# First 16 message tiles gathered from x during the setup and normalised in place by VectorE

**Profile.** One profiled execution on the slowest core, in us unless ns is written; L12 is line 12 of the kernel. 1 busy time (PEld: TensorE's weight loads), 2 busy tenths in 40 slices (PEclk: granted clock), 3 DMA queues, 4 the chain that ended last, 5 costly groups with the idle time before them and its releaser, 6 DMA issues. The chain is left out here.

```text
span 4230.4 us, 41991 instructions
## 1 busy us (share of the span) xinstructions
PE 2267.0 (54%) x6940; PEld 1196.1 (28%) x6940; DVE 2704.2 (64%) x4190; ACT 1722.0 (41%) x1956; POOL 3151.6 (74%) x3324
## 2 busy tenths in 40 slices
PE   4777777767777777676623333333333333333345
PEld 2434344434434444343611111111111111111123
DVE  6545544545554554454547778777787778877896
ACT  2222222222222222222225556655565556655572
POOL 5777777777777777777777777777777777777775
PEclk8656666666666566666556666665666656656666
DMA  5454454455445445444124444444444444444452
GB/s 180 153 171 161 148 174 163 149 164 173 148 159 178 148 156 181 149 155 148 55 82 157 153 169 170 160 153 157 169 164 160 146 169 169 160 157 152 162 179 85
DMA packets 194922, 654.37 MB, mean 155 GB/s; under 512 B 72994, under 2 KB 78169, under 8 KB 180188
## 3 DMA queue, kind: packets, MB, share of 16 engines
q10 hardware_dynamic: 69641, 476.37, 30.2%
q0 software_dynamic: 106080, 162.38, 15.6%
q1 hardware_dynamic: 18931, 12.95, 1.0%
HBM read 379.26 MB, written 272.16 MB: 154 GB/s over the span
## 5 line engine op out<-in xcount | busy, mean ns | idle before, releaser
L405 POOL DMA_INDIRECT h_src<-h_tab,sources x1582 | 1502.1, 950 | 507.1 <-issue 472.7
L956 POOL DMA_INDIRECT fetched<-tab,sources x1575 | 1488.6, 945 | 480.4 <-issue 480.1
L1256 PE MATMUL zb_ps<-fetched,ident 128*128 128x496 f32 (+7 forms) x440 | 407.9, 1018 | 1021.8 <-DMA fetched<-tab,sources 1021.8
L439 PE MATMUL hw<-w_twice,soft 128*128 128x128 f32 x1612 | 525.4, 425 | 548.2 <-DVE msg L630 544.2
L606 DVE TENSOR_SCALAR zc<-z,b1h 128x512 f32<-128x512 f32 x248 | 161.3, 650 | 862.5 <-PE z L424 860.8
L439 PEld LDWEIGHTS hw<-w_twice,soft 128*128 128x128 f32 x1612 | 381.5, 292 | 921.8 <-issue 894.0
L509 ACT ACTIVATE lg<-zc 128x512 f32<-128x512 f32 x248 | 136.3, 550 | 1203.7 <-DVE zc L606 1070.0
L1121 DVE TENSOR_TENSOR_SCAN units<-mask,zb_ps 128x512 f32<-128x512 f32 (+7 forms) x220 | 255.7, 1162 | 402.4 <-PE zb_ps L1256 386.5
L441 PE MATMUL hw<-w_twice,edge 128*128 128x128 f32 x1612 | 469.5, 390 | 0.0
L1249 PE MATMUL zb_ps<-units,ident 128*128 128x496 f32 (+7 forms) x440 | 314.1, 807 | 244.3 <-DVE pw_ps L1125 238.8
L998 ACT ACTIVATE wt<-wt 128x496 f32<-128x496 f32 (+7 forms) x220 | 131.2, 596 | 766.3 <-DVE wt L1124 761.5
(11 more groups left out here) (221 smaller groups left out, 3359.1 us busy)
## 6 DMA issues: line engine op xcount, KB each, us to landing
rbf<-in_rbf_t ACTq DMA_DIRECT2D x61, 1664.0 KB
s<-rows ACTq DMA_DIRECT2D x48, 1984.0 KB, 7.0
h_src<-h_tab SPq DMA_DIRECT2D x3840, 0.2 KB
fetched<-tab SPq DMA_DIRECT2D x3712, 0.5 KB
edge<-in_ef_t ACTq DMA_DIRECT2D x61, 832.0 KB, 7.6
s<-rows ACTq DMA_DIRECT2D x61, 832.0 KB, 4.6
v<-zeros ACTq DMA_DIRECT2D x61, 832.0 KB
vin<-v ACTq DMA_DIRECT2D x48, 992.0 KB
```

The costliest lines, as they stand in the source:

```text
L405: nc.gpsimd.indirect_dma_start(g[k % 2][:, t, :], None, d.h1_tab, bass.IndirectOffsetOnAxis(m.sources[:, edge_at:edge_at + 1], 0)).then_in ...
L439: nc.tensor.matmul(out[:, at:at + P], soft[k % 2][:, col:col + P], m.w2_twice[:, :], start=(r == 0), stop=False, skip_group_check=True)
L956: nc.gpsimd.indirect_dma_start(g[k % G2][:, t, :], None, d.tab2, bass.IndirectOffsetOnAxis(m.sources[:, edge_at:edge_at + 1], 0)).then_inc ...
L1256: nc.tensor.matmul(out[:, :, 1:], m.ident[:, :], g[k % G2][:, 0:SIZES2[k], c].rearrange("p t c -> p c t"), start=False, stop=True, skip_gr ...
```

**Timings so far.**

| what | us |
|---|---|
| median of three runs | 4236.2 (4227.97 to 4238.16) |
| profiled execution | 4232.41 (span 4230.4) |
| GpSimd busy | 3151.6 (74%) |
| VectorE busy | 2704.2 (64%) |
| TensorE busy, matmuls | 2267.0 (54%) |
| ScalarE busy | 1722.0 (41%) |
| first gather starts | 27.20 |
| last gather of the sum phase starts | 2010.51 |

**Task.**

```python
def _layernorm(x, axis=-1, eps=1e-05):
    m = jnp.mean(x, axis=axis, keepdims=True)
    v = jnp.var(x, axis=axis, keepdims=True)
    return (x - m) / jnp.sqrt(v + eps)
...
def _L0_gnn_ref(new_node, rbf, edge_f, src, dst, W1, b1, W2, b2, W3, b3):
    h = softplus_b05(rbf @ W1 + b1) @ W2 + b2
    edge_f_new = edge_f @ W3 + b3
    m = new_node[src] * h + edge_f_new
    return jax.ops.segment_sum(m, dst, num_segments=N)
...
h = jnp.maximum(_layernorm(x, axis=-1), 0.0)
x = x + _L0_gnn_ref(h, edge_attr_128, edge_attr_64, src, dst, ...)
h = jnp.maximum(_layernorm(x, axis=-1), 0.0)
x = x + _L1_gnn_ref(h, ...)      # attention with a softmax over each node's edges
```

**Change tried.** GpSimd issues the first 16 gathers in the setup block, from `x` itself into a new buffer `raw`, as soon as the edge sources have landed. At the start of the sum phase VectorE waits for them and computes the mean and variance of their rows in place, ScalarE takes the square root, and after its other preparations VectorE writes the normalised rows to the first 16 tiles of `g[0]`. GpSimd starts its loop at tile 16 of chunk 0. The semaphore counts are adapted, and three semaphores are dropped or merged.

```diff
+RAW = 16
 ...
 def tiles_arrived(n):
-    return sum(2 * c for j, y, c in STEPS if y == z and j <= k and j % 2 == k % 2) - len(by_row)
+    normalised = 2 * GROUP if k % 2 == 0 and z < RAW // (2 * GROUP) else 0
+    return sum(2 * c for j, y, c in STEPS if y == z and j <= k and j % 2 == k % 2) - len(by_row) - normalised
 ...
 # setup_phase, gpsimd
             nc.gpsimd.iota(m.early.row_base_i[:, :], ...)
+            pool.wait_ge(s.sources_in, 16)
+            for t in range(RAW):
+                nc.gpsimd.indirect_dma_start(m.early.raw[:, t, :], None, d.x,
+                                             bass.IndirectOffsetOnAxis(m.sources[:, t:t + 1], 0)).then_inc(s.raw_in, 16)
 ...
 # sum_phase, gpsimd
-            pool.wait_ge(s.sources_in, 16)
             for k in range(CHUNKS):
-                for t in range(SIZES[k] - (k in FETCHED1)):
+                for t in range(0 if k else RAW, SIZES[k] - (k in FETCHED1)):
 ...
 # sum_phase, scalar
             for k in range(2):
                 load_rbf(k)
                 load_edge(k)
+            act.wait_ge(s.raw_var, 1)
+            nc.scalar.activation(m.early.raw_stat[:, RAW:2 * RAW], m.early.raw_stat[:, RAW:2 * RAW], ACT.Sqrt).then_inc(s.raw_std, 1)
             nc.scalar.preload_act_table_set("natural_log_exp_and_others")
 ...
 # sum_phase, vector
             ch.step(nc.vector.memset(open_t[:, :], 0.0))
+            raw, raw_sq, mean, var = m.early.raw[:, :, :], m.early.raw_sq[:, :, :], m.early.raw_stat[:, 0:RAW], m.early.raw_stat[:, RAW:2 * RAW]
+            dve.wait_ge(s.raw_in, 16 * RAW)
+            variance(nc, ch, s.raw_var, raw, raw, raw_sq, mean, var)
             prepare(nc, dve, s, m)
+            ch.then_wait(relu_of_norm(nc, ch, s.raw_std, 1, g[0][:, 0:RAW, :], raw, var))
 ...
             def message(n):
-                dve.wait_ge(s.gather1_in[k % 2][zi], 16 * tiles_arrived(n))
+                if tiles_arrived(n):
+                    dve.wait_ge(s.gather1_in[k % 2][zi], 16 * tiles_arrived(n))
```

More of the change, by code:

```diff
@@ L70 @@
 assert 2 <= LAG < ZGROUPS and K % 2 == 0 and GROUP == 4 and GROUP * P == BANK
+assert RAW % (2 * GROUP) == 0 and RAW < K
 assert STARTS2[-1] == T and max(SIZES2) == K2 and CB * (K2 + 1) == BANK and (CHUNKS2 - 1) % G2 == 0 and (G2 - 1) * K2 >= NB
@@ L87, with __init__ @@
 class Chain:
-    def __init__(self, eng, sem):
-        self.eng, self.sem, self.n = eng, sem, 0
+    def __init__(self, eng, sem, done=0):
+        self.eng, self.sem, self.n = eng, sem, done
     def step(self, ins):
@@ L265, in _ @@
             finish(2)
+            m.setup_steps = ch.n
 def prepare(nc, dve, s, m):
@@ L317, in prepare, with search_table @@
     ch.then_wait(nc.vector.tensor_scalar(m.carried[:, :], m.carried[:, :], -1.0, None, ALU.add))
-def search_table(nc, dve, s, m):
-    ch = Chain(dve, s.table_dve)
+def search_table(nc, dve, s, m, done):
+    ch = Chain(dve, s.setup_dve, done)
     dve.wait_ge(s.table_in, 32)
@@ L516, in spread_mask @@
                 if k < 2 or SIZES[k] != SIZES[k - 2]:
-                    nc.scalar.copy(mask_of(k)[:, :, 0:1], zeros[:, 0:C // 4].unsqueeze(2)).then_inc(s.mask1_zero, 1)
+                    nc.scalar.copy(mask_of(k)[:, :, 0:1], zeros[:, 0:C // 4].unsqueeze(2))
                 nc.scalar.copy(mask_of(k)[:, :, 1:], over_channels(m.same[:, STARTS[k]:STARTS[k + 1]], C // 4)).then_inc(s.mask1_ready, 1)
@@ L647, in _ @@
                     if n + 1 == SEARCH_AT[0]:
-                        search_table(nc, dve, s, m)
+                        search_table(nc, dve, s, m, m.setup_steps)
                     below_nodes(SEARCH_AT.index(n + 1) // WB)
@@ L977, in spread_mask @@
                     if k < 2 or SIZES2[k] != SIZES2[k - 2]:
-                        nc.scalar.copy(some(tile, k)[:, :, 0:1], no_weight[:, :].unsqueeze(2)).then_inc(s.mask2_zero, 1)
+                        nc.scalar.copy(some(tile, k)[:, :, 0:1], no_weight[:, :].unsqueeze(2))
                     nc.scalar.copy(some(tile, k)[:, :, 1:], same).then_inc(s.mask2_ready, 1)
@@ L1309, in __init__ @@
         self.table_ready = sem("table_ready")
-        self.table_dve = sem("table_dve")
         self.below_ready = sem("below_ready")
@@ L1358, in __init__ @@
         self.mask1_ready = sem("mask1_ready")
-        self.mask1_zero = sem("mask1_zero")
         self.sum_dve = sem("sum_dve")
@@ L1392, in __init__ @@
         self.num_copied = sem("num_copied")
-        self.mask2_zero = sem("mask2_zero")
         self.soft_dve = sem("soft_dve")
@@ L1414, in __init__ @@
         self.sources_in = sem("sources_in")
+        self.raw_in = sem("raw_in")
+        self.raw_var = sem("raw_var")
+        self.raw_std = sem("raw_std")
         self.row_at_in = sem("row_at_in")
@@ L1534, in __init__ @@
         self.search_node = sb("search_node", [P, WB])
+        self.raw = sb("raw", [P, RAW, C])
+        self.raw_sq = sb("raw_sq", [P, RAW, C])
+        self.raw_stat = sb("raw_stat", [P, 2 * RAW])
 def gnn_kernel(nc, x, src, src_fetched1, src_fetched2, dst_ext, dst_rows, rbf_t, ef_t, W1, b1, W2, b2, W3, b3, wlin_t, b_lin, wout_t,
```

**Predicted.** The prediction took GpSimd's 1,582 row gathers, about 1.25 us each, to pace the first edge pass. Starting 16 during setup was to bring the second pass about 17 us earlier: 4236 - 17 = 4219, predicted as 4220 us, range 4206 to 4238.

**After the run.** Run time stayed within half a per cent, down by 0.3%.

The changed kernel took 4223.59 us (median of eight runs, 4221.47 to 4226.31) against 4237.59 us for the kernel before in eight runs: a ratio of 0.997 with a 95% interval of 0.9959 to 0.9981, so 14.0 us faster, with 8 to 17 us in the interval. The profiled executions show only 8.7 us of it (4232.41 and 4223.74 us): that of before lay 5.2 us under its median, that of after on its own.

The account below looks back on a forecast made before the run.

Parts of the forecast that it names:

- some 26 us: First edge pass: the compute side must make up this much on GpSimd, and should well before the pass ends.
- 78.7 us of waits for gathers: First edge pass: VectorE's total waiting for GpSimd's gathers, claimed as the room for the compute side to catch up.
- The rival: Odd chunks: serial row fetch, 66 us for 64 us of gathers, cannot catch up; time about 4246 us; slower given 0.09.
- 17 us of lead: First edge pass: tile 16 starts near 32 us, not 49; GpSimd stays 17 us ahead for the rest.
- the two long gathers: Start of GpSimd's gathers: the slow first ones, 1.75 and 2.25 us, counted again for the early gathers.
- The setup was to end 5 us later: Setup block: 16 gathers end near 31 us, so setup ends near 31.5 us; before, just before 26.4 us.
- The first clamp was to come at 50 us: Start of the first edge pass: VectorE's later start and about 6.5 us of normalising move it from 41.4 us.
- the row fetch: Start of the first edge pass: SyncE's fetch moves from 33.8 to about 44 us.

**Why the prediction was right in its sign and too large by 3 us.**

It forecast a gain of 17 us on the 4236 us known then, rounded to 4220 us, between 4206 and 4238; measured were 4223.59 us, 14.0 us under the 4237.59 us of all eight runs of before. The interval of the gain, 8 to 17 us, reaches to the forecast, so the times alone do not show the miss; the starts of the gathers do.

**The main cause.** GpSimd's row gathers, one per 1.25 us, set the end of the first edge pass, and GpSimd had idled 24.95 us of the setup because the table was not yet stored. With the first 16 gathers taken from x it starts at 9.48 us in place of 27.20; its lead, by which a gather starts earlier than the same one of before, is 16.14 us at tile 16 (the 17th gather). With the normalising left out and the early gathers kept, the kernel gained the same 14.0 us (4219.72 against 4233.67 us): the early gathers are the gain. The other way round, operations of VectorE that held the gathers of the kernel before back by 4.45 us made it 3.8 us slower.

**The late start of the compute side costs nothing that the runs show.** The prediction said that some 26 us that VectorE, TensorE and ScalarE lag behind GpSimd would be made up from VectorE's 78.7 us of waits for gathers. With only a late start put into the kernel before, by 12.3 us at the first clamp (VectorE's first operation on TensorE's results), the time was 4232.87 against 4233.67 us (0.999 to 1.0009). In the changed kernel the last messages of the first chunk of 26 tiles, chunk 0, come 11.8 us later than before, those of chunk 15 still 4.3 us later, those of chunk 18 already 9.5 us earlier, and from there on VectorE follows GpSimd. The rival, that the fetch of the last tile of each odd chunk, row by row by SyncE, has no slack to catch up with, falls with it: in the changed kernel the fetch began at 51.13 us in place of 33.79, and GpSimd was never stopped for it.

**The step that failed: what VectorE takes from GpSimd.** The sum counted 17 us of lead as kept for the rest of the pass, and took the two long gathers at the start of the kernel before (1.75 and 2.25 us) as a price of starting. Both are wrong: the lead was 16.14 us at tile 16 and 12.78 at the 51st gather. With the compute side merely late, the first gather took 1.09 us, and the two long ones moved to 41.95 and 43.93 us, with VectorE's cast and its comparison of two inputs. A gather begun during an operation of VectorE with two inputs in SBUF, the on-chip memory of the operands, ended about 0.8 us after it: with eight additions of 1.76 us put into the kernel before, seven gathers over them took 1.48 to 1.49 us in place of 0.95, tile 16 came 4.45 us late, and the kernel was 3.8 us slower. The Trainium skill, page "SBUF — State Buffer", states in its section "SBUF: two separate sides" that VectorE and GpSimd share a pair of ports, which whichever starts first locks for its whole instruction while the other waits, among others a VectorE operation with two inputs in that memory against a GpSimd operation that reads there. The 1.49 us agree with it for gathers that begin second. For a gather that begins first the trace differs: a two-input operation begun at 41.01 us, 0.35 us into a gather, took its usual 1.22 us. In the changed kernel the setup's own two-input passes fall on the gathers from x (three of 2.03 to 2.17 us, 3.5 us more than their usual 0.95), and the normalising of the raw rows, a cast of the destinations and their comparison fall on four later ones (1.14, 1.67, 2.26 and 2.00 us, 3.3 us more). The last 3.3 us are the fall of the lead from 16.14 us at tile 16 to 12.78 at the 51st gather. With the normalising left out the lead there was 14.87 us; that this part of the loss reaches the time is not shown, as both kernels gained 14.0 us.

**Two steps of the start that missed without a price.** The setup was to end 5 us later, at 31.5 us, because GpSimd still issued; it ended at 26.5 us, as before, the other engines going on while GpSimd gathered until 32.86 us. The first clamp was to come at 50 us and came at 56.63, and the row fetch at 51.13 in place of 44: VectorE got the rows from x only at 39.55 us, 6.7 us after the end of their last gather. In that stretch (27 to 42 us) the DMA engines were 0.99 busy with the first loads of the sum phase; that these held the rows up was not tried.

**What stays open.** In the profiled pair the lead falls on from 12.78 us to 9.94 at the end of the first pass and 8.06 at the last gather of the program, with no wait that explains it. Of the 2.8 us to the end of the pass, 0.45 are one more gather that begins in a two-input operation (VectorE's first for the search of the destinations): 2.98 us in the changed kernel, 2.53 in the one before. Most of the rest is the mean interval of two gathers: from the 101st to the last gather of the pass it was 1.2505 us in the kernel before, 1.2521 in the changed one, 1.2507 with the late start, 1.2492 with the twelve two-input additions. 1.5 ns over 1,481 gathers are 2.3 us. Each kernel has one profiled execution, so whether this pace goes with the kernel or changes from one execution to the next is open, as is its cause. The lead of 10 to 13 us in this pair and the gain of 14.0 us between medians both lie within the interval of 8 to 17 us. The semaphores that the change drops or merges are dropped in each kernel with early gathers, and what they alone are worth was not measured.

**What to carry to other kernels.**

Where one engine's chain of gathers sets the pace, look for the stretch in which it waits for data that it could take from elsewhere. Work moved to another engine was free here: VectorE waited 78.7 us for the chain, and even a first clamp 27 us late was made up. Moving more than the idle stretch holds brought nothing: 24 tiles gained 11.8 us where 16 gained 14.0, on two chips with overlapping intervals. And check the operations that the moved work adds for what they take from the pacing engine itself: sums with one input took nothing from the gathers here, operations with two inputs in SBUF up to 2.0 us from a gather that began in them, casts up to 1.0 us.

**What the runs showed of the hardware.**

- A gather begun in an operation of VectorE with two inputs in SBUF ended 0.81 to 0.83 us after it, unless a cast followed at once; one begun shortly before was not lengthened (the changed kernel's gather from 40.66 us took 0.95 us, though a two-input operation ran from 41.01 to 42.23 us), nor was that operation (1.22 us, as usual).
- Where one of the two inputs was in PSUM, TensorE's result memory, gathers were not held: 77 gathers of the changed kernel began at least 0.3 us before the end of a multiplication of gathered rows by TensorE's results, and each took 0.94 to 0.96 us. So these multiplications took nothing from the gathers.
- Casts in SBUF lengthened gathers as well. With the normalising left out, the gather from 28.05 us, begun in a cast from int32 of 0.93 us, took 1.60 us; in the kernel before, one begun at 95.87 us in a cast from fp32 to bf16 of 1.20 us took 1.96 us and ended 0.82 us after it. Other than with the two-input operation, a gather begun before a cast was lengthened too: the changed kernel's from 44.62 us, 0.61 us ahead of a cast, took 1.67 us and ended 0.13 us after the cast. So did, in the kernel before, one begun at 98.13 us in a two-input operation with a cast right behind it: it took 2.49 us and ended 0.11 us after that cast.
- Operations as long as the gather interval hid the hold: twelve two-input additions of 1.25 us each cost the gathers next to nothing (0.95 to 0.97 us), eight of 1.76 us cost them 4.45 us.
- The other engines left the setup at 26.5 us while GpSimd's 16 gathers ran until 32.86 us; with 24 gathers VectorE's first operation of the sum phase came at 28.28 us in place of 26.79, still long before their end at 42.83 us.
